# A new order of the steps of two interleaved batches in a hybrid attention, scan and DFT layer

**Trace summary.** How to read it: one execution, slowest core, us unless ns; L and a number is a source line. 1 busy time by engine, 2 the same in 40 slices (tenths; PEclk the granted TensorE clock), 3 DMA queues, 4 the chain that set the end, 5 groups by cost and what they waited for, 6 DMA issues and landing times.

```text
span 172.1 us, 3588 instructions; the slowest of 8 cores (169.0 to 172.1 us)
## 1 busy us (share of the span) xinstructions
PE 139.3 (81%) x1459; PEld 93.4 (54%) x1459; DVE 135.9 (79%) x215; ACT 83.0 (48%) x185; POOL 63.8 (37%) x58
## 2 busy tenths in 40 slices
PE   7999989999999999977884756578975758846992
PEld 2586656878999768464473624333542223322482
DVE  1648996568565597696589799999799999999874
ACT  2263594244241616233076786698838437920010
POOL 6022000042564597010010003137739569568230
PEclk9999999999999999995799996996999999999999
DMA  5770000000000000000000000000000000000002
GB/s 120 182 170 4 4 0 4 0 6 6 4 0 4 4 4 0 4 0 0 4 0 0 0 0 4 0 0 0 0 4 0 0 0 2 0 0 0 0 0 61
DMA packets 5008, 2.53 MB, mean 15 GB/s; under 512 B 2112, under 2 KB 4736, under 8 KB 4992
## 3 DMA queue, kind: packets, MB, share of 16 engines
q1 hardware_dynamic: 4992, 2.31, 6.0%
HBM read 2.05 MB, written 0.26 MB: 13 GB/s over the span
## 4 chain that ended last, share of the span: by engine, by line
PE 40%; DVE 32%; issue 15%; ACT 10%; POOL 2%; DVEq 0%; POOLq 0%; ACTq 0%
PE PS L467 11%; DVE arena L1231 9%; PE PS L618 6%; ACT arena L754 3%; ACT arena L838 3%; PE PS L516 3%; PE PS L356 2%; DVE PS L1215 2%; PE PS L509 2%; PE PS L349 2%; DVE conv L1157 2%; POOL work L937 2%; DVE arena L1103 1%; DVE work L1080 1%; PE PS L503 1%
## 5 line engine op out<-in xcount | busy, mean ns | idle before, releaser
L958 POOL TENSOR_TENSOR arena<-arena,c_sb 128x1024 f32<-128x1024 f32 x15 | 35.0, 2352 | 32.9 <-DVE arena L1231 24.1
L1231 DVE TENSOR_TENSOR_SCAN arena<-arena,PS 128x1024 f32<-128x1024 f32 x16 | 35.9, 2273 | 0.1
L618 PE MATMUL PS<-arena,tb 128*128 128x512 f32 x64 | 31.2, 616 | 0.0
L467 PE MATMUL PS<-work 64*64 64x72 f32 (+1 forms) x832 | 29.5, 223 | 0.8 <-DVE work L1080 0.8
L467 PEld LDWEIGHTS PS<-work 64*64 64x64 f32 x832 | 27.4, 133 | 5.0 <-issue 4.2
L838 ACT ACTIVATE arena<-delta,negA 128x255 f32<-128x255 f32 x64 | 26.7, 497 | 4.3 <-DVE arena L1231 4.3
L937 POOL TENSOR_TENSOR work<-work 128x576 f32<-128x576 f32 (+1 forms) x12 | 14.6, 1227 | 35.6 <-DVE work L1072 35.6
L592 PE MATMUL PS<-bcs,pick_s 128*128 128x256 bf16 x64 | 12.1, 288 | 19.2 <-DVE PS L1215 11.0
L592 PEld LDWEIGHTS PS<-bcs,pick_s 128*128 128x128 bf16 x64 | 5.3, 101 | 30.9 <-DVE PS L1215 14.9
L1215 DVE TENSOR_TENSOR PS<-PS,du 128x1024 f32<-128x1024 f32 x16 | 18.9, 1219 | 1.2 <-PE PS L592 1.1
L618 PEld LDWEIGHTS PS<-arena,tb 128*128 128x128 f32 x64 | 11.4, 197 | 9.5 <-issue 8.2
(11 more groups left out here) (176 smaller groups left out, 228.3 us busy)
## 6 DMA issues: line engine op xcount, KB each, us to landing
df<-in_dft SPq DMA_DIRECT2D x1, 320.0 KB, 4.6
xin<-in_L_attn_a_x SPq DMA_DIRECT2D x1, 256.0 KB, 3.4
win<-in_L_attn_b_W_in SPq DMA_DIRECT2D x1, 256.0 KB, 5.4
convw_b<-in_L_attn_b_conv_w SPq DMA_DIRECT2D x1, 256.0 KB, 5.6
out_x<-x SPq DMA_DIRECT2D x2, 128.0 KB, 1.8
wqkv<-in_L_attn_a_W_attn SPq DMA_DIRECT2D x1, 192.0 KB, 5.3
tb<-in_tab SPq DMA_DIRECT2D x1, 154.0 KB, 3.4
wout<-in_L_attn_b_W_out SPq DMA_DIRECT2D x1, 128.0 KB, 5.2
```

The lines of the kernel that those rows point to most:

```text
L467: mm = pe.matmul(pairs(b)[h, q, c0:ZC], lhs[b][h, q, 0:NL], rhs[b][h, q, c0:ZC], start=True, stop=True)
L618: mm = pe.matmul(bank(b, 0), ident, hc[b][:, k % 2, :, n, :], start=(k == 0 and n == 0), stop=(k == NU - 1 and n == NQ - 1))
L958: pool.tensor_tensor(hc[b][:, k % 2].rearrange("p d n t -> p d (n t)"), hst[b][:, k % 2].rearrange("p d n t -> p d (n t)"), c_sb[b][:, k % ...
L1231: dve.tensor_tensor_scan(flat(hst[b][:, k % 2]), flat(dA[b][:, k % 2]), flat(driven(b)), 0.0, ALU.mult, ALU.add).then_inc(E["h_ready"][b], 1)
```

**Starting point.**

| what | value |
|---|---|
| time, median of 3 runs | 173.79 us (171.65 to 174.87) |
| time of the profiled execution | 173.9 us |
| its span, slowest core | 172.1 us (cores: 169.0 to 172.1) |
| PE busy | 139.3 us (81%), 1459 matmuls |
| DVE busy | 135.9 us (79%), 215 instructions |
| ACT busy | 83.0 us (48%) |
| POOL busy | 63.8 us (37%) |
| chain that ended last | PE 40%, DVE 32%, issue 15%, ACT 10% |
| granted clock, mean | 0.96 to 0.98 |

**Reference program.**

```python
# attention with landmarks: 16 heads of 8, 64 landmarks, T = 256, C = 128
L = softmax(q @ k_l.T)              # 256 x 64 for each head
P = iterative_inv(softmax(q_l @ k_l.T))
N = softmax(q_l @ k.T)              # 64 x 256
y = L @ (P @ (N @ v))
...
def _iterative_inv(K, n_iter=6):
    V = K.swapaxes(-1, -2) / max_column_sum
    for _ in range(n_iter):
        KV = K @ V
        V = 0.25 * V @ (13*I - KV @ (15*I - KV @ (7*I - KV)))
    return V
...
x = x + attention(layernorm(x))
x = x + real(ifft(fft(layernorm(x)) @ w)) + bias
# state-space block: 256 channels, 16 states
u = silu(conv(x_)); delta = softplus(...)
state = exp(delta * A) * state + delta * B_t * u     # scan over t
y = sum_n(state * C_t) + u * D;  y = y * silu(res);  x = x + y @ W_out
x = x + real(ifft(fft(layernorm(x)) @ w)) + bias
```

**Patch.** The order of the steps changes on four engines. In the iterations L's tiles come earlier: `L.0/1`, `LT.0/1` and `L_sums/0` move ahead. TensorE gets to `proj/0` before `square.5/1` and not after it. In the scan batch 0 runs somewhat further ahead of batch 1. Besides this, x3, x3b and x4 share the memory of x1, x1b and m_xn, some semaphores are merged, and the last cube computes all 72 columns of a head (8 before). The diff, cut (the table's lines are whole where shown):

```diff
 "PE":
-        cube.0/1 square.1/0 fold_back/0 square.1/1 cube.1/0 cube.1/1 square.2/0 square.2/1 cube.2/0 cube.2/1
-        fold_projections/0 square.3/0 square.3/1 cube.3/0 cube.3/1 square.4/0 LT.0/0 square.4/1 L.1/0 cube.4/0 L.0/1
-        square.5/0 cube.4/1 LT.1/0 cube.5/0 square.5/1 LT.0/1 L_sums/0 L.1/1 L_values/0 proj/0 cube.5/1 f/0 LT.1/1
-        L_sums/1 L_values/1 norm/0 conv/0 res/0 x2T/0 proj/1 f/1 delta/0 norm/1 bc/0 conv/1 res/1 x2T/1 b.0/0 c.0/0
...
+        fold_back/0 cube.0/1 fold_projections/0 square.1/0 LT.0/0 L.0/1 cube.1/0 square.1/1 square.2/0 L.1/0 cube.1/1
+        cube.2/0 LT.0/1 square.2/1 square.3/0 cube.2/1 cube.3/0 LT.1/0 square.3/1 square.4/0 cube.3/1 cube.4/0
+        L_sums/0 square.4/1 square.5/0 L.1/1 cube.5/0 cube.4/1 L_values/0 proj/0 square.5/1 f/0 LT.1/1 cube.5/1
+        L_sums/1 L_values/1 norm/0 conv/0 proj/1 res/0 f/1 x2T/0 delta/0 bc/0 norm/1 x2T/1 conv/1 res/1 b.0/0 c.0/0
...
 "POOL":
-        G.5/0 G.5/1 proj/0 proj/1 ffn1/0 ffn1/1 scan.0/0 scan.1/0 scan.0/1 scan.1/1 scan.2/0 scan.2/1 scan.3/0
-        scan.3/1 scan.4/0 scan.4/1 scan.5/0 scan.5/1 scan.6/0 scan.6/1 scan.7/0 out/0 out/1
...
+        G.4/1 proj/0 ffn1/0 G.5/1 proj/1 scan.0/0 ffn1/1 scan.0/1 scan.1/0 scan.2/0 scan.1/1 scan.2/1 scan.3/0
+        scan.4/0 scan.3/1 scan.5/0 scan.4/1 scan.5/1 scan.6/0 scan.6/1 scan.7/0 out/0 out/1
...
 "DVE":
-        L_sub.1/0 L.0/1 S.5/0 L_sub.0/1 cube.4/1 cube.5/0 S.5/1 L_sums/0 L.1/1 L_values/0 L_sub.1/1 proj/0 cube.5/1
-        ffn1/0 stats/0 norm/0 L_sums/1 conv/0 L_values/1 cut_v/0 cut_res/0 proj/1 u/0 ffn1/1 stats/1 sres/0 norm/1
-        delta/0 soft/0 conv/1 bc/0 cut_v/1 cut_res/1 drive.0/0 u/1 scan.0/0 drive.1/0 sres/1 scan.1/0 delta/1 bc/1
-        soft/1 drive.0/1 scan.0/1 drive.2/0 drive.1/1 scan.1/1 scan.2/0 drive.2/1 drive.3/0 scan.2/1 scan.3/0
...
+        cube.3/1 cube.4/0 L_sums/0 S.5/0 S.4/1 L.1/1 cube.5/0 cube.4/1 L_values/0 L_sub.1/1 proj/0 S.5/1 ffn1/0
+        stats/0 cube.5/1 norm/0 L_sums/1 conv/0 L_values/1 cut_v/0 proj/1 u/0 cut_res/0 ffn1/1 stats/1 sres/0 delta/0
+        norm/1 soft/0 conv/1 bc/0 cut_v/1 cut_res/1 drive.0/0 u/1 scan.0/0 sres/1 drive.1/0 scan.1/0 delta/1 bc/1
+        soft/1 drive.0/1 drive.2/0 scan.0/1 drive.1/1 scan.2/0 scan.1/1 drive.3/0 drive.2/1 scan.3/0 scan.2/1
...
-        x1, x1b, x2, x3, x3b, x4 = (each(n, [P, TT, C]) for n in ("x1", "x1b", "x2", "x3", "x3b", "x4"))
-        m_xn = each("m_xn", [P, TT, C])
+        x1, x1b, x2, m_xn = (each(n, [P, TT, C]) for n in ("x1", "x1b", "x2", "m_xn"))
+        x3, x3b, x4 = x1, x1b, m_xn
...
             def cube(b, j):
                 pe.wait_ge(E["S_ready"][b], j + 1)
                 keep_busy(bank(b, 2), IDLE["cube"][NITER * b + j])
-                by_head(b, Sz, Sz, first_column(j), E["cube_ps"][b])
+                by_head(b, Sz, Sz, 0, E["cube_ps"][b])
```

**Estimate beforehand.** TensorE was taken to bound the iterations, then VectorE the scan, with only the join able to shrink: 173.8 - 2.3 - 1.2 = 170.3 us, between 167.5 and 173.6 us.

**After the run.** Run time went down by 3.6%.

The kernel after took 166.16 us (median of 4 runs, 165.68 to 166.92), the kernel before 172.94 us (4 runs, 171.65 to 174.87). The ratio is 0.964, with a 95% interval of 0.955 to 0.973. The profiled execution has spans of 162.4 to 165.1 us on the eight cores, against 169.0 to 172.1 us before. Executions in which the four cores of one half of the chip, or of both, ran at a lower clock and took longer are left out of all ratios here.

A forecast was written before the change was run, and what follows sets the result against it.

The forecast's parts named there:

- neither the iterations nor the scan can shrink: Iterations: TensorE busy 7.81 of 8 us; scan: VectorE full for 56 us; no instruction removed, so neither stretch gets shorter.
- the join between them, from 70 to 84 us: Between iterations and state scan, where batch 0 leaves late: the only stretch the new order can shorten, by 2.3 plus 1.2 us.
- the projection comes 2.3 us earlier: Before batch 0's projection: one square less on TensorE (1.13 us) and no wait for the reciprocal (about 1.1 us).
- the join from the projection to 84 us gives another microsecond: Behind the projection, 2.0 us of idle TensorE: L's last pieces spread earlier save 1 us or so, entered as 1.2.
- The granted clock of 0.74 and 0.69: Lowered clock in the stretch behind the projection; if it no longer fell, a little more gain than the sum.
- the scan keeps its length: State scan, 56 us of drives and scans on VectorE: its start moves, its length stays, nothing is taken back.
- an in-order engine could be made to wait for the wrong thing: Strongest counter-case: an engine, for instance GpSimd, waits for the wrong batch, giving 174.5 us; slower by over 2%: 0.08.
- 0.1 us a batch for the wider last cube: Last cube of the iterations, 72 columns for 8: a cost of about 0.1 us for each batch.
- The rival's seven stalls of 0.5 us: One 0.5 us stall for each of 7 later pairs of scan units eats the gain: 174.5 us; no separate chance given.

**Why the prediction was wrong on the size, and where it was right.**

The main cause: the new order lets TensorE, which bounds the kernel up to batch 0's projection, reach that projection about 5.2 us earlier (74.20 to 68.96 us for yT, the product that releases it, median of the cores). It does so with one square less in front and almost no waits, and the scan keeps the lead. The new order alone, without any other edit, took 165.87 us, against 166.16 us for the whole change and 173 us for the kernel before. I forecast 170.3 us, at least 167.5 us, and measured was 166.16 us. The direction was right, and the sum was about half of what came.

- **That neither the iterations nor the scan can shrink, so that the gain lies in the join between them, from 70 to 84 us: wrong for TensorE's part, and it is the step that failed.** I took TensorE's 7.81 us busy of 8 for full, and put the softmaxes before 31 us at nothing without a reason. But small waits add up. On core 2 of the kernel before TensorE waited 3.4 us from 12 us to the projection: 1.3 us in the softmaxes, 1.0 us in the iterations and L's scores, 1.1 us for yT. After, only 0.5 us for yT are left. The forecast had the last of the three alone. With the new middle in place (the new order of the steps between the first Y and the scan, picker copies at the front), the rest of the change, of which the softmaxes' order stands ahead of the projection, brings its input 1.85 us earlier (70.81 to 68.96 us).
- **That the projection comes 2.3 us earlier, 1.13 us for the square behind it and 1.1 us for the reciprocal of L's sums: the mechanisms were right, the sizes off.** With the square alone put back ahead of the projection, yT comes 2.16 us later: the square's own length and a wait of 0.96 us for an input that is late. The wait for yT did not go away, it fell from 1.1 to 0.5 us.
- **That the join from the projection to 84 us gives another microsecond: wrong.** From yT to batch 0's convolution it takes 9.03 us before and 9.05 us after. The granted clock of 0.74 and 0.69, on which I built, was that of the profiled core alone; the clock of the seven others stayed at 1.00 from 74 to 86 us. From the projection to the first drive 0.4 us more was won.
- **That the scan keeps its length: right for the kernel after.** First to last drive takes 54.7 to 55.9 us on the cores of both kernels. But it is not so in any order: with the old order of the scan's steps behind the new middle it takes 57.3 us, and the time is 168.76 us. The copy of c, behind a decay on ScalarE, then comes 2.3 us later (core 7), and TensorE waits 2.46 us for it (core 2) ahead of batch 1's products.
- **That an in-order engine could be made to wait for the wrong thing: it is real, but not where I put it.** It does not happen in the kernel after. It happened when the new middle was tried with GpSimd's 3.73 us of picker copies inside the iterations, just ahead of batch 0's G: 176.52 us, with TensorE idle for 3.1 us. The trace shows the queue: that G's input was finished at 61.84 us, and it started at 66.03 us, right after the copies. The Trainium skill says so in general ("PSUM — Partial Sum Buffer", Engine vs sequencer instructions): ScalarE, VectorE and GpSimd take their queues strictly in order, and matmuls too start and complete in program order. This trace agrees for GpSimd.
- **The parts do not add.** At the projection's input the softmaxes' order alone gives 0.43 us. The middle's order alone, with GpSimd's picker copies just ahead of batch 0's G, costs 2.5 us; with the copies moved to the front it gives 3.39 us, and all together give 5.24 us. After the first Y the old order turns the weights, which wait 1.42 us for batch 1; the new one has batch 0's scores and square there, so it keeps what the softmaxes' order wins.
- **The sums.** The forecast's own terms were 1.13 and 1.1 us, entered as 2.3, and "1 us or so", entered as 1.2; 0.1 us a batch for the wider last cube was named and left out. That moves the forecast by half a microsecond at most. The rival's seven stalls of 0.5 us come to 3.5 us, which would have given 173.8 and not 174.5 us.

The removed waits and the square make 2.9 + 1.15 = 4.1 us of the 5.24 us. The last microsecond is busy time of TensorE (58.85 us from 12 us to the projection on core 2 before, 56.64 us after, of which the square is one part), and it is not put down to single rows.

The timed medians fell by 6.8 us, and the end of VectorE's work on the median core of the two profiled executions by 5.4 us. The recorded spans account for most of the difference. Over the executions, the median core took 169.6 us with the kernel before (12 executions, taken beside the later runs) and 163.5 us with the kernel after (4), so 6.1 us less, and the slowest core 171.0 and 164.4 us, 6.6 us less. The profiled execution of the kernel after was the slowest of its four. Why the slowest core of the kernel before lies further from the others was not tried.

**What to carry to other kernels.**

Where one engine looks full (here 7.81 us of 8), sum its remaining waits over the whole stretch up to the step that the next stage needs, and ask what stands in front of that step without being needed by it; here that was 2.9 us of waits and a square of 1.15 us, of 173 us. A reordering is to be tried as a whole on all engines: one long step that is not urgent (3.7 us of copies), ahead of the step that a tight loop waits for, turned a gain of 2.7% into a loss of 2.3% (1.3 to 3.4%). Before a stage's time is read from the slowest core, the others are worth a look.

**What the runs showed of the hardware that was not expected.**

TensorE's clock fell after a pause, and the pause then cost more than its length. With the new middle alone, and GpSimd's 3.7 us of picker copies just ahead of batch 0's G, core 2 (window and length; then busy us of PE, PEld, DVE, ACT and POOL; then the granted clock, PEclk, and DMA):

```profile
65.00:68.00 3.00, 0.35 (x12) 0.20 (x8) 0.47 (x1) 0.00 (x0) 2.42 (x2) 1.00 0.00 0
68.00:72.00 4.00, 3.57 (x48) 2.02 (x49) 3.85 (x5) 0.26 (x1) 0.78 (x2) 0.73 0.00 0
72.00:76.00 4.00, 4.00 (x65) 3.48 (x68) 1.84 (x4) 0.00 (x0) 0.94 (x1) 0.50 0.01 4
```

After the idle 3.1 us the granted clock went down to 0.50, which is the 1.2 GHz level, while the engine was busy again. With the 3.7 us of copies moved to the front, the projection's input came 5.9 us earlier (76.73 to 70.81 us).

The cores of one execution differ in whether this happens. In the execution of the kernel after, cores 5 and 7 run the same steps within 0.03 us of each other from 60 us up to a pick at 95 us. Core 5's windows from 92 us on, and then core 7's:

```profile
92.00:97.00 5.00, 1.96 (x12) 0.99 (x11) 4.93 (x9) 3.78 (x7) 0.00 (x0) 1.00 0.00 0
97.00:101.00 4.00, 2.05 (x10) 1.47 (x8) 3.97 (x4) 4.00 (x12) 2.41 (x2) 1.00 0.01 4
```

```profile
92.00:97.00 5.00, 1.96 (x9) 0.88 (x8) 4.93 (x9) 3.56 (x7) 0.00 (x0) 0.80 0.00 0
97.00:101.00 4.00, 4.00 (x11) 2.97 (x10) 3.96 (x4) 3.96 (x10) 2.42 (x2) 0.50 0.01 4
```

Batch 1's delta products (L577) took, on core 5 and then on core 7:

```profile
97.16 1.89 PE L577 MATMUL PS<-u,wxdt 128*128 128x256 f32 x8
```

```profile
98.40 3.59 PE L577 MATMUL PS<-u,wxdt 128*128 128x256 f32 x8
```

TensorE had been busy for the same 1.96 us of the 5 us on both cores, yet the granted clock stayed at 1.00 on one and fell to 0.50 on the other. With the slower products VectorE waited 0.9 us for what follows from them, with the faster ones not at all, and core 7 ended 1.0 us later (164.1 for 163.1 us). Over the eight cores the ends of this execution lie 2.7 us apart.
